# Channel attention of a fused four-block kernel: q and k biases through a free channel direction, half of the Gram matrix by a transpose, merged small operations in the pooling score, and new static orders

### Which function is being tuned?

```python
def _L2_conv_ref(x, qkv_w, qkv_b, proj_w, proj_b):
    xt = x.transpose(0, 2, 3, 1).reshape(b, n, c)          # n = 1024 pixels, c = 256 channels
    x_norm = _layer_norm_lastdim(xt)                       # over the 256 channels, no scale, no offset
    qkv = jnp.einsum('bnc,oc->bno', x_norm, qkv_w) + qkv_b
    q, k, v = (qkv[:, :, 0], qkv[:, :, 1], qkv[:, :, 2])   # after a reshape to b, n, 3, 8 heads, 32
    attn = jnp.einsum('bnhi,bnhj->bhij', q, k) * hd ** -0.5
    attn = jax.nn.softmax(jnp.clip(attn, -50.0, 50.0), axis=-1)
    attn = jnp.where(jnp.isnan(attn), 1.0 / hd, attn)
    out = jnp.einsum('bhij,bnhj->bhin', attn, v)
    ...
def _L3_conv_ref(x, w1, b1, w2, b2):                       # kernels 1, 3, 5, 7, 9, 11, 13
    gap = jnp.mean(x, axis=(2, 3))
    hmid = jax.nn.relu(jnp.einsum('bc,ec->be', gap, w1) + b1)
    s = jax.nn.relu(jnp.einsum('be,ce->bc', hmid, w2) + b2)
    q_s = jnp.clip(jnp.floor(s), 0, n_k - 2).astype(jnp.int32)
    ...
    return (s - q_s) * pool[q_s + 1] + (q_s + 1 - s) * pool[q_s] + x
x = x + _L2_conv_ref(_gn(x), ...)
x = x + _L3_conv_ref(_gn(x), ...)
```

### Which lines change?

XNT holds each normed pixel minus 1 in every channel (bias PBI = -0.5 m r - 1), and the column of ones goes. Since the layer norm leaves a channel sum of zero, the weights W2Q and W2K can lose, once, their mean over input channels plus bias/256 of each output; the product with the shifted rows then contains the bias. That makes SROW, the `rows` products and the one-row products in T1 and A superfluous. The centred weights are made at the start of the D stream by 10 products (two of them on one row) and two VectorE subtractions. The second half of the Gram matrix is computed for its own 128 columns only; its other block is the transpose of the first half's block, made by TensorE from the copy in SBUF. In the score of L3, pairs of operations are merged. All orders and bank tables are rewritten; one line of one order is shown, the diff leaves the rest and the step names out. A wait on the new PE step list for the setup is added.

```diff
 PE_ORDER = """
-F11 A17 F1 A30 F1 A6 F1 A9 F1 A11 F1 A1 F2 C4 F2 C1 A10 C2 A7 B1 A16 F1 A9 C2 B2 A3 B1 A2 F1 B3 A5
...
+F11 A17 F1 A26 F1 A4 F1 A11 F1 A14 F1 A2 F2 C4 F1 C1 F1 A11 C1 A3 C1 A15 B1 A3 F1 A1 C1 A6 C1 B2 A4
...
@@ -334,16 +342,15 @@
 
 
         G, U, PS = sb("G", [P, CC, N]), sb("U", [P, CC, N]), sb("PS", [P, 4, N])
-        SQX = sb("SQX", [P, QT * (C + 1)])
-        SQ = SQX[:, 0:CC * N].rearrange("p (c n) -> p c n", c=CC)
+        SQX = sb("SQX", [P, QT * C])
+        SQ = SQX[:, :].rearrange("p (c n) -> p c n", c=CC)
         XNT = SQX[:, :].rearrange("p (t c) -> p t c", t=QT)
         VAR = PS[:, 2, :]
         SCALED = PS[:, 0, :]
         XM = PS[:, 1::2, :]
-        SROW = SQX[64:65, 0:2 * C]
-        BUF = sb("BUF", [P, CC * (C + 1)])
+        BUF = sb("BUF", [P, CC * C])
         GRAM = BUF[:, :].rearrange("p (c n) -> p c n", c=CC)
-        WE = BUF[:, 0:CC * C].rearrange("p (c n) -> p c n", c=CC)
+        WE = GRAM
         T1 = sb("T1", [P, CC, C])
         PAT = T1
         RB = T1[:, 0, :].rearrange("p (t o) -> p t o", t=QT)
...
@@ -747,9 +755,9 @@
                 e.wait_ge(*act_d.at(b, "ln_ln3"))
                 e.activation(PVR[:, :], PVR[:, :], ACT.Exp, scale=-0.5).then_inc(*act_d.step("ln_rstd3"))
                 yield
-                e.wait_ge(*dve_d.at(b, "pb3"))
+                e.wait_ge(*dve_d.at(b, "pbi"))
                 for t in range(QT):
-                    e.activation(XNT[:, t, 0:C], bank("D", b, f"xnT{t // 2}")[:, C * (t % 2):C * (t % 2) + C], ACT.Identity,
+                    e.activation(XNT[:, t, :], bank("D", b, f"xnT{t // 2}")[:, C * (t % 2):C * (t % 2) + C], ACT.Identity,
                                  bias=PBI[:, t:t + 1], scale=PVR[:, t:t + 1]).then_inc(*act_d.step(f"xnt{t}"))
                     yield
 
@@ -1259,12 +1267,6 @@
                                                op0=ALU.mult, op1=ALU.mult).then_inc(*dve_b.step(f"xm{cc}_{half}"))
                         yield
 
-            def ones_column(b):
-
-                e.wait_ge(*pe_b.at(b, "sums2_1"))
-                e.memset(XNT[:, :, C:C + 1], 1.0).then_inc(*dve_d.step("xnt_ones"))
-                yield
-
             def pixel_stats(b):
 
                 for t in range(QT):
@@ -1282,20 +1284,18 @@
                 e.tensor_tensor(PVR[:, :], PSQ[:, :], PDS[:, :], ALU.add).then_inc(*dve_d.step("ln_var3"))
                 yield
                 e.wait_ge(*act_d.at(b, "ln_rstd3"))
-                e.scalar_tensor_tensor(out=PBI[:, :], in0=PMS[:, :], scalar=-0.5, in1=PVR[:, :], op0=ALU.mult, op1=ALU.mult)\
-                 .then_inc(*dve_d.step("pb3"))
+                e.tensor_tensor(PBI[:, :], PMS[:, :], PVR[:, :], ALU.mult).then_inc(*dve_d.step("pb3"))
+                e.wait_ge(*dve_d.at(b, "pb3"))
+                e.tensor_scalar(PBI[:, :], PBI[:, :], -0.5, -1.0, ALU.mult, ALU.add).then_inc(*dve_d.step("pbi"))
                 yield
 
             def gram(b):
                 for m in range(CC):
-                    e.wait_ge(*pe_d.at(b, f"gram{m}"))
-                    e.tensor_copy(GRAM[:, m, :], bank("D", b, f"gram{m}")[:, 0:C + 1]).then_inc(*dve_d.step(f"gram{m}"))
+                    e.wait_ge(*pe_d.at(b, "gramT" if m else "gram0"))
+                    e.tensor_copy(GRAM[:, m, :], bank("D", b, f"gram{m}")[:, 0:C]).then_inc(*dve_d.step(f"gram{m}"))
                     yield
 
             def channel_softmax(b):
-                e.wait_ge(*pe_d.at(b, "rows"))
-                e.tensor_copy(SROW, bank("D", b, "rows")[0:1, 0:2 * C]).then_inc(*dve_d.step("srow"))
-                yield
                 e.wait_ge(*pe_d.at(b, "A"))
                 S = bank("D", b, "A")[:, 0:CC * P].rearrange("p (c j) -> p c j", c=CC)
                 for j in range(4):
@@ -1389,32 +1389,29 @@
                 e.wait_ge(*dve.at(b, "sc0"))
                 e.tensor_scalar(SC[:, :], SC[:, :], 0.0, None, ALU.max).then_inc(*dve.step("sc"))
                 e.wait_ge(*dve.at(b, "sc"))
-                for cc in range(CC):
-
-                    e.tensor_scalar(CGE[:, cc, :], KIDX[:, :], SC[:, cc:cc + 1], None, ALU.is_le).then_inc(*dve.step(f"cge{cc}"))
-                e.wait_ge(*dve.at(b, "cge1"))
+                e.tensor_tensor(CGE[:, :, :], KIDX[:, :].unsqueeze(1).broadcast_to([P, CC, KPOOL + 1]),
+                                SC[:, :].unsqueeze(2).broadcast_to([P, CC, KPOOL + 1]), ALU.is_le).then_inc(*dve.step("cge"))
+                e.wait_ge(*dve.at(b, "cge"))
                 e.tensor_reduce(QS[:, :], CGE[:, :, 1:6], AX.X, ALU.add).then_inc(*dve.step("qs"))
                 e.tensor_tensor(EQ[:, :, :], CGE[:, :, 0:KPOOL], CGE[:, :, 1:KPOOL + 1], ALU.subtract).then_inc(*dve.step("eq"))
                 e.wait_ge(*dve.at(b, "eq"))
                 e.tensor_tensor(FB[:, :], SC[:, :], QS[:, :], ALU.subtract).then_inc(*dve.step("fb"))
-                e.tensor_scalar(FS[:, :], QS[:, :], 1.0, None, ALU.add).then_inc(*dve.step("fs0"))
-                e.wait_ge(*dve.at(b, "fs0"))
-                e.tensor_tensor(FS[:, :], FS[:, :], SC[:, :], ALU.subtract).then_inc(*dve.step("fs"))
+                e.scalar_tensor_tensor(out=FS[:, :], in0=QS[:, :], scalar=1.0, in1=SC[:, :], op0=ALU.add,
+                                       op1=ALU.subtract).then_inc(*dve.step("fs"))
                 e.wait_ge(*dve.at(b, "fs"))
-                for cc in range(CC):
-                    e.tensor_scalar(WKP[:, cc, :], EQ[:, cc, :], FS[:, cc:cc + 1], None, ALU.mult).then_inc(*dve.step(f"ws{cc}"))
-                e.wait_ge(*dve.at(b, "ws1"))
+                e.tensor_tensor(WKP[:, :, :], EQ[:, :, :], FS[:, :].unsqueeze(2).broadcast_to([P, CC, KPOOL]),
+                                ALU.mult).then_inc(*dve.step("ws"))
+                e.wait_ge(*dve.at(b, "ws"))
                 for cc in range(CC):
                     e.scalar_tensor_tensor(out=WKP[:, cc, 1:KPOOL], in0=EQ[:, cc, 0:KPOOL - 1], scalar=FB[:, cc:cc + 1],
                                            in1=WKP[:, cc, 1:KPOOL], op0=ALU.mult, op1=ALU.add).then_inc(*dve.step(f"wb{cc}"))
                 e.wait_ge(*dve.at(b, "wb1"))
-                for cc in range(CC):
-                    e.tensor_scalar(COEF[:, cc, :], WKP[:, cc, :], GR[:, cc:cc + 1], None, ALU.mult).then_inc(*dve.step(f"cf{cc}"))
+                e.tensor_tensor(COEF[:, :, :], WKP[:, :, :], GR[:, :].unsqueeze(2).broadcast_to([P, CC, KPOOL]),
+                                ALU.mult).then_inc(*dve.step("cf"))
                 e.tensor_scalar(C1[:, :], GB[:, :], 2.0, None, ALU.mult).then_inc(*dve.step("c1"))
                 e.wait_ge(*dve.at(b, "c1"))
-                e.tensor_tensor(C0[:, :], COEF[:, :, 0], GR[:, :], ALU.add).then_inc(*dve.step("c0"))
-                e.wait_ge(*dve.at(b, "c0"))
-                e.tensor_scalar(C0[:, :], C0[:, :], 1.0, None, ALU.add).then_inc(*dve.step("coef"))
+                e.scalar_tensor_tensor(out=C0[:, :], in0=COEF[:, :, 0], scalar=1.0, in1=GR[:, :], op0=ALU.add,
+                                       op1=ALU.add).then_inc(*dve.step("coef"))
                 yield
 
             def window3(b, cc):
@@ -1521,12 +1518,16 @@
                     e.tensor_scalar(W2V[:, cc, :], W2V[:, cc, :], W2M[:, cc:cc + 1], None, ALU.subtract)\
                      .then_inc(*dve_cen.step(f"w2v{cc}"))
                 yield
+                e.wait_ge(*pe_cen.at(0, "centre"))
+                for n, (w, label) in enumerate(((W2Q, "w2q"), (W2K, "w2k"))):
+                    off = bank("N", 0, "centre")[:, n * C:(n + 1) * C].unsqueeze(1).broadcast_to([P, CC, C])
+                    e.tensor_tensor(w[:, :, :], w[:, :, :], off, ALU.subtract).then_inc(*dve_cen.step(label))
+                yield
 
             def stream_d(b):
                 if b == 0:
                     yield from before_d()
                 yield from channel_norm(b)
-                yield from ones_column(b)
                 yield from pixel_stats(b)
                 yield from gram(b)
                 yield from channel_softmax(b)
@@ -1826,6 +1827,18 @@
                          .then_inc(*pe_b.step(f"op{cc}_{half}"))
                         yield
 
+            def centred_weights():
+
+                s = take("N", 0, "centre", dve_cen, "w2k")
+                e.wait_ge(late_loaded, 16 * LATE_N)
+                for n, w in enumerate((W2Q, W2K)):
+                    at = slice(n * C, (n + 1) * C)
+                    for cc in range(CC):
+                        e.matmul(s[:, at], mat("mean256"), w[:, cc, :], start=(cc == 0), stop=False)
+                    mm = e.matmul(s[:, at], mat("mean256")[64:65, :], ROWS[:, at], start=False, stop=True)
+                mm.then_inc(*pe_cen.step("centre"))
+                yield
+
             def pixel_rows(b):
                 for t in range(4):
                     s = take("D", b, f"xnT{t}", act_d, f"xnt{2 * t + 1}")
@@ -1842,31 +1855,24 @@
                 for m in range(CC):
                     s = take("D", b, f"gram{m}", dve_d, f"gram{m}")
```

(118 more changed lines are left out.)

### What did one profiled run look like?

The page is one execution under the profiler, slowest core; times in us unless marked ns, Lnnn a source line. Parts: engine busy times, 40 slices in busy tenths (PEclk is TensorE's granted clock), DMA queues, the critical chain, the costliest instruction groups (busy, mean ns, idle before and its releaser), DMA issues.

```text
span 779.7 us, 9375 instructions
## 1 busy us (share of the span) xinstructions
PE 664.2 (85%) x3384; PEld 313.0 (40%) x3384; DVE 555.0 (71%) x1057; ACT 418.3 (54%) x703; POOL 34.6 (4%) x26
## 2 busy tenths in 40 slices
PE   4948995798999999899999999997498487898585
PEld 3634343243233454343534542443154153545221
DVE  3567148622848585835999989878998976866695
ACT  0303644649688596446875947756856535402301
POOL 3300002000002000000030000000200000000000
PEclk9968997899999999999999999998798889899799
DMA  7350132001000220001004000020000010000101
GB/s 261 104 137 2 55 78 77 2 1 55 1 1 19 64 76 0 2 1 55 0 2 91 11 1 3 14 95 0 1 1 1 0 55 1 0 1 1 55 0 54
DMA packets 15055, 26.87 MB, mean 34 GB/s; under 512 B 3313, under 2 KB 7057, under 8 KB 14882
## 3 DMA queue, kind: packets, MB, share of 16 engines
q1 hardware_dynamic: 11712, 22.80, 9.7%
q10 hardware_dynamic: 3298, 3.48, 1.5%
HBM read 14.09 MB, written 4.19 MB: 23 GB/s over the span
## 4 chain that ended last, share of the span: by engine, by line
PE 51%; DVE 24%; ACT 15%; issue 6%; SPq 1%; POOL 1%; DMA 1%; ACTq 0%; DVEq 0%; POOLq 0%
PE PSB L1616 11%; PE PSB L1744 6%; PE PSB L1725 5%; PE PSB L1650 3%; PE PSB L1758 3%; PE PSB L1637 3%; DVE PA_ L1459 3%; DVE NEGMAX L1130 3%; PE PSB L2015 3%; DVE HB L1454 3%; PE PSB L1710 2%; PE PSB L1690 2%; PE PSB L1825 2%; PE PSB L1574 1%; SPq L468 1%
## 5 line engine op out<-in xcount | busy, mean ns | idle before, releaser
L1130 DVE TENSOR_REDUCE NEGMAX<-PSB 128x2 f32<-128x512 f32 x128 | 78.6, 680 | 15.0 <-PE PSB L1690 14.7
L607 ACT ACTIVATE PT<-PSB 128x512 f32<-128x512 f32 x128 | 65.7, 604 | 31.1 <-PE PSB L1710 31.0
L2015 PE MATMUL PSB<-PA_,PT 128*128 128x512 f32 x112 | 58.6, 658 | 15.8 <-DVE PA_ L1459 7.0
L1744 PE MATMUL PSB<-XNP,WTAP 64*64 64x512 f32 x576 | 63.4, 591 | 0.0
L1690 PE MATMUL PSB<-KST,QST 96*128 96x256 f16 x256 | 41.7, 310 | 12.6 <-DMA KST<-KL 7.3
L1459 DVE TENSOR_TENSOR PA_<-HB 128x1024 f32<-128x1024 f32 x40 | 48.9, 1223 | 4.8 <-PE PSB L2015 4.0
L1454 DVE TENSOR_TENSOR HB<-PA_ 128x1024 f32<-128x1024 f32 x40 | 51.0, 1274 | 0.6
L671 ACT ACTIVATE U<-PSB 64x512 f32<-64x512 f32 x32 | 26.6, 830 | 31.5 <-PE PSB L1744 30.9
L939 POOL TENSOR_TENSOR GA<-GA,PT 128x1024 f32<-128x1024 f32 x8 | 20.9, 2634 | 497.8 <-ACT PT L635 497.8
L1710 PE MATMUL PSB<-QST,KST 98*128 98x512 f16 x128 | 37.4, 408 | 4.7 <-ACT PT L607 1.8
L2015 PEld LDWEIGHTS PSB<-PA_,PT 128*128 128x128 f32 x112 | 20.8, 202 | 47.7 <-issue 43.5
(11 more groups left out here) (293 smaller groups left out, 1278.0 us busy)
## 6 DMA issues: line engine op xcount, KB each, us to landing
XF<-in_x SPq DMA_DIRECT2D x8, 512.0 KB, 3.9
QST<-QH SPq DMA_DIRECT2D x32, 128.0 KB, 2.7
...
```

The costliest lines, as they stand in the source:

```text
L607: e.activation(PROB[:, 4 * kt + j, :], bank("A", b, f"st{g}_{kt}_{j}")[:, :], ACT.Exp)\
L1130: e.tensor_reduce(NEGMAX[:, h, 2 * j:2 * j + 2], bank("A", b, f"s{h}_{j}")[:, :].rearrange("p (t k) -> p t k", t=2), AX.X, ALU.max, negate ...
L1744: mm = e.matmul(banks[gi][64 * half:64 * half + 64, :], WTAP[rows, cc, tap(2 * cc + gi, dy, dx), :], XNP[rows, cc, dy + 16 * half:dy + 16 ...
L2015: mm = e.matmul(bank("L", b, f"acc0_{cc}", half)[:, :], DG[:, cc, k, :], PA4[:, cc, 1 + 16 * half:17 + 16 * half, 1:1 + W], start=(k == 0) ...
```

### How long did it take before?

| | us |
|---|---|
| measured, median of 3 runs (lowest to highest) | 782.01 (777.88 to 782.92) |
| span of the profiled execution | 779.7 |
| TensorE busy (PE) | 664.2, 85% |
| VectorE busy (DVE) | 555.0, 71% |
| ScalarE busy (ACT) | 418.3, 54% |
| chain that ended last, share by engine | PE 51%, DVE 24%, ACT 15%, issue 6% |

### What did the forecast say?

TensorE was taken to bound the kernel where the change acts: about 21 us saved in four images, less 4 us for centring, plus 1 us for the score, 18 us at best. Three quarters, 14 us, gave 768 us, range 757 to 777.

### Faster or slower?

Run time went down by 1.5%.

| | before | after |
|---|---|---|
| measured median (4 runs each) | 780.55 us | 769.13 us (767.84 to 769.91) |
| ratio to before, 95% interval | | 0.9849 (0.9817 to 0.988) |
| span of the profiled execution | 779.7 us | 768.1 us |
| TensorE busy, matmul instructions | 664.2 us, 3384 | 643.6 us, 3328 |
| VectorE busy | 555.0 us | 552.5 us |

What follows compares the result with a forecast made beforehand.

Steps and rivals of the forecast that it cites:

- TensorE sets the pace: Ninth to twenty-seventh slices, TensorE at 8 or 9: work taken from it there should shorten the span nearly one for one.
- 1.9 + 1.2 + 0.8 = 3.9 us: TensorE work removed per image: `rows` products 1.9 us, two one-row products in T1 1.2 us, two in A 0.8 us.
- Half of the second Gram half: Gram products, each image: 16 instructions at half price save 1.8 us; transpose 0.2 us and copy round trip perhaps 0.3 us.
- the sum: Whole kernel: 5.2 us of TensorE per image, about 21 us in four; 21 - 4 + 1 = 18 us at best.
- A busy share of 90% or more in a slice: Profile sign: TensorE slices at 8 or 9, Gram stages in slices marked 9, 9, 9 and 8, show TensorE setting the pace.
- Centring the weights costs 20 instructions: Once per kernel: 20 instructions of up to 256 columns at 0.22 us, about 4 us of TensorE, plus two VectorE passes.
- The merged score: Pooling score: five operations of about 0.2 us leave a serial chain; only the last image's 1 us surely counts.
- A quarter of the sum is lost to waiting: Around slices 28 to 33 TensorE is not the limit; about three quarters of 18 us is taken, 14 us.
- its rival: New fixed order, all four images: waiting costs 5 us an image over the saving, near 792 us; slower by over 1% 0.05.
- The strongest way to a slower kernel: Mid-Gram, transpose needs a VectorE copy; behind pooling, TensorE and everything ordered behind wait, ending near 792 us; slower by over 1% 0.05.

### Why was the prediction right, and which of its steps missed?

The kernel was measured at 769.13 us against a forecast of 768 us, and beside its variants at 767.83 us. The main cause of the gain is that the products which carried the q and k biases (the row of pixel sums, and the one-row products in T1 and A) left TensorE, which is the pace setter in channel attention. Putting them back in all four images, with the Gram product in full in both kernels compared, lengthened the span from 769.0 to 786.3 us, 17.3 us. The timed runs say 15 us (ratios to the kernel before 0.9862 and 1.0057); the traced execution of the longer kernel was the longest of its ten. Nothing else differs between the two kernels. The centring and the merged score were never timed apart; their sizes are read from the traces.

- **TensorE sets the pace, so work taken from it shortens the span nearly one for one.** Right for the bias products, taken stage by stage. With them put back, images 1, 2 and 3 each took 3.6, 3.7 and 3.6 us longer, and the products' elapsed time in the last image's chain is 3.61 us (0.53, 0.86, 0.52, 1.06 and 0.64). The forecast's 1.9 + 1.2 + 0.8 = 3.9 us was close. Image 0 moved by 6.4 us, but the end of image 0 also lay 2.7 us apart in two executions of one and the same kernel. "One for one" holds for the stage as a whole and not at each place: in image 2, where ScalarE had been the later one, the products outlasted it, the chain moved to TensorE, and where ScalarE hands on to VectorE the delay was 1.2 us; how the other 2.5 us built up later in that stage was not followed.
- **Half of the second Gram half is 1.8 us an image, less 0.5 us for the transpose.** The size of the piece was right: it fell from 3.45 to 1.78 us in the last image. The step to four images was wrong. With the full product back, images 0 to 2 ended within 0.2 us of where they had been, and the last one 1.8 us later. In image 0 a transfer of row maxima ran from 296.6 to 299.8 us; TensorE had been idle for the last 1.55 us of it, and the longer product filled that wait. In image 1 the chain ran over VectorE at that place, in image 2 over ScalarE. The term was worth 1.8 us in the trace and 3.8 us by the timed medians (771.65 and 767.83 us), and not the 5.2 us (4 x 1.3) of the sum; the 2 us between the two figures stay open. A busy share of 90% or more in a slice of 19.5 us was too coarse a sign: a wait of 1.6 us hides in such a slice.
- **Centring the weights costs 20 instructions, about 4 us of TensorE.** Too large: it is six products in 12 instructions, and they took 3.16 us of the chain.
- **The merged score surely saves 1 us in the last image only.** The size was right: from the comparison to the first use of its weights the chain fell from 2.86 to 1.90 us. But the score of image 2 was on the chain as well and fell from 2.77 to 1.73 us.
- **A quarter of the sum is lost to waiting where TensorE is not the limit.** This step was wrong, though the total came out. The new operations under the old orders and bank tables gained as much as the 18 us that the sum had called its best: 17.9 us in one measurement and 19.4 us in the next (ratios 0.9771 and 0.9752). Waiting did hide most of the Gram term, but nothing was missing from the sum as a whole. What brought the gain down were the rewritten orders and bank tables. The new operations under the old ones ran at 763.25 us beside 767.83 us under the new ones (ratios to the kernel before 0.9752, 0.973 to 0.9774, and 0.9803, 0.9783 to 0.9824). Most of that lies between the ends of images 0 and 1: 164.4 us with TensorE idle for 11.0 us, against 159.9 us with 6.4 us, for the same 153.4 and 153.5 us of TensorE work. The forecast had the orders in its rival only, not as a term of the sum. That this loss of 4.0 us was about as large as the deduction for waiting is luck.
- **The strongest way to a slower kernel: the transpose waits for a copy in mid-Gram, and the fixed order makes everything behind it wait.** The wait exists and is small: TensorE was idle for 2.3 us ahead of the transpose in all four images together, where 5 us an image had been feared. The other half, that new orders can cost, came true at 4.0 us. It did not make the kernel slower.

Two further runs bear the first point out. With all removed work put back in images 0 to 2 only, the span was 779.2 us; in the last image only, 771.2 us; the kernel as changed had 768.1 us. The medians were 778.82, 773.82 and 769.13 us. So 10 to 11 us of the gain lie in the first three images. That the trace of the kernel after showed only 2.5 us of gain when image 2 was through (652.4 us before, 649.9 us after) is in large part what the new orders took back: with the old ones that mark came at 645.0 us, 7.4 us earlier than before. The centring, 3.16 us on the chain ahead of image 0's channel attention, also falls before it.

The transpose itself costs next to nothing. In the chain it is one instruction of 0.11 us; the columns that it spares the second Gram half took 1.67 us (3.45 - 1.78) where that work was on the chain. The Trainium skill, "TensorE: Matmul & The Clock Gate", Part 4: PE-mode transpose, gives about 275 ns for a 128 x 128 transpose in bfloat16 inside a kernel, and says that its output goes to PSUM, so that a VectorE copy is needed behind it. The trace comes close to that with float32: 273 ns at the least and 300 ns in the median, with the copy (418 ns in the median) behind each.
